# A top-1 expert layer after a scan: rounds of expert tiles that drain separately, fill rows stored from ScalarE's queue, centered w2 and b2

## What was changed

The loop over the 18 pairs becomes a loop over two rounds on TensorE, ScalarE and VectorE: within a round nothing of the next is transposed, multiplied or copied, and ScalarE normalizes all pairs of the round before it goes on. The eight fill stores are issued by ScalarE after its last first-half normalization. SyncE keeps w1 loads 12 tiles ahead in round 1 (4 before), and stores the spare blank rows after the loads of w2 and b2. VectorE sums w2 and b2 over the output channels and subtracts the mean; then the sum of residual and expert output has mean zero, and the second layer norm is `y * rstd`, without `nmr2`.

```diff
--- before.py
+++ after.py
@@ -25,6 +25,7 @@
 REST = (N + E * (P - 1)) // P - MAIN
 LISTED = [12, MAIN + REST - 12]
 PAIRS = MAIN // 2
+ROUNDS = [(DONE[1] // 2 * r, [DONE[1] // 2, PAIRS][r]) for r in range(2)]
 QUADS = [(q, q + 2) for q in range(0, PAIRS - 2, 2)] + [(PAIRS - 2, PAIRS - 1), (PAIRS - 1, PAIRS)]
 
 
@@ -37,6 +38,9 @@
 
 
 WARM = 9
+
+
+AHEAD = 12
 
 
 
@@ -97,6 +101,8 @@
         w2 = sb("w2", [P, E, H // P, C])
         b1 = sb("b1", [P, E * H // P])
         b2 = sb("b2", [P, E * C])
+        w2_sum = sb("w2_sum", [P, E * H // P])
+        b2_sum = sb("b2_sum", [P, E])
 
         RING, RING4 = 2, 4
         keep = sb("keep", [P, RING4, S])
@@ -167,7 +173,6 @@
         st2 = sb("st2", [P, MAIN + REST, 6])
         mv2 = sb("mv2", [P, MAIN + REST, 2])
         rstd2 = sb("rstd2", [P, MAIN + REST])
-        nmr2 = sb("nmr2", [P, MAIN + REST])
 
         low = ctx.enter_context(nc.psum_tensor("gate_banks", [P, 4, 512], f32))
         pre_ps, k_ps, route_ps = [low[:, 0, :], low[:, 1, :]], low[:, 2, :], low[:, 3, :]
@@ -182,6 +187,7 @@
         ld_x = sems("x_loaded", B)
         gbias_ready, half_ready, eps_ready = sem("gate_bias_ready"), sem("half_ready"), sem("eps_ready")
         cold_ready = sem("cold_ready")
+        sums_ready, w2_ready, b2_ready = sem("w2_b2_sums_ready"), sem("w2_centered"), sem("b2_centered")
         blank_ready, blank_stored, marks_ready = sem("blank_ready"), sem("spare_rows_blanked"), sem("token_numbers_ready")
         rt_dve, rt_pe = sem("router_dve"), sem("router_pe")
         norm_ready, inv_norm_ready = sem("router_norms_ready"), sem("router_inverse_norms_ready")
@@ -244,13 +250,13 @@
             sp.dma_start(router_w[:, :], router_w_d).then_inc(ld_rt, 16)
             for s in range(1, B):
                 sp.dma_start(xT[:, tok(s)], xT_d[:, tok(s)]).then_inc(ld_x[s], 16)
-            sp.wait_ge(blank_ready, 1)
-            sp.dma_start(xs_dram[SPARE:ROWS, :].rearrange("(t p) c -> p t c", p=P),
-                         blank[:, :].unsqueeze(1).to_broadcast([P, SPARE_TILES, W])).then_inc(blank_stored, 16)
             sp.wait_ge(z_done, 2)
             sp.dma_start(b1[:, :], b1_d).then_inc(ld_b1, 16)
             sp.dma_start(w2[:, :, :, :], w2_d.rearrange("e (k p) c -> p e k c", p=P)).then_inc(ld_w2, 16)
             sp.dma_start(b2[:, :], b2_d.rearrange("e c -> (e c)").partition_broadcast(P)).then_inc(ld_b2, 16)
+            sp.wait_ge(blank_ready, 1)
+            sp.dma_start(xs_dram[SPARE:ROWS, :].rearrange("(t p) c -> p t c", p=P),
+                         blank[:, :].unsqueeze(1).to_broadcast([P, SPARE_TILES, W])).then_inc(blank_stored, 16)
 
             def load_w1(i):
                 e = experts_of(ENG.SP, i, 4)
@@ -266,26 +272,25 @@
                 return sum(TB * len(b) for u, b in enumerate(UNITS) if round_of_unit(u) == r)
 
             sp.wait_ge(table_done, 1)
-            for i in range(0, DONE[1], 4):
+            load_w1(0)
+            load_w1(4)
+            sp.wait_ge(scattered[0], 16 * scatters(0))
+            load_rows(0)
+            load_w1(8)
+            load_rows(4)
+            load_rows(8)
+
+            sp.wait_ge(table_done, 2)
+            for i in range(DONE[1], DONE[1] + AHEAD, 4):
                 load_w1(i)
-            sp.wait_ge(scattered[0], 16 * scatters(0))
-            for i in range(0, DONE[1], 4):
-                load_rows(i)
-
-            sp.wait_ge(blank_stored, 16)
-            sp.wait_ge(fill_done, 1)
-            for e0 in range(0, E, 4):
-                at = load_values(ENG.SP, fill[0:1, e0:e0 + 4], SPARE - P, "an expert has at most N rows of its REG")
-                for i in range(4):
-                    sp.dma_start(xs_dram[bass.ds(at[i], P), :], blank[:, :]).then_inc(filled, 16)
-            sp.wait_ge(table_done, 2)
-            load_w1(DONE[1])
             sp.wait_ge(scattered[1], 16 * scatters(1))
             sp.wait_ge(filled, 16 * E)
-            for i in range(DONE[1], MAIN, 4):
+            sp.wait_ge(blank_stored, 16)
+            load_rows(DONE[1])
+            for i in range(DONE[1] + 4, MAIN, 4):
                 load_rows(i)
-                if i + 4 < MAIN:
-                    load_w1(i + 4)
+                if i + AHEAD - 4 < MAIN:
+                    load_w1(i + AHEAD - 4)
 
             with sp.If(rest_used(ENG.SP, sp) > (MAIN - DONE[LAST]) * P):
                 e = experts_of(ENG.SP, MAIN, REST)
@@ -376,7 +381,7 @@
             def down(q, e):
                 pe.wait_ge(gelu_done, q + 1)
                 if q == 0:
-                    pe.wait_ge(ld_w2, 16)
+                    pe.wait_ge(w2_ready, 1)
                 if q >= 2:
                     pe.wait_ge(o_read, q - 1)
                 for j in range(2):
@@ -418,18 +423,19 @@
             x_part(7)
             h_part(7)
             rank(3)
-            x_transpose(0)
-            x_transpose(1)
-            up(0)
-            for q in range(PAIRS):
-                if q + 2 < PAIRS:
-                    x_transpose(q + 2)
-                if q + 1 < PAIRS:
-                    up(q + 1)
-                if q % 2 == 0:
-                    pe.wait_ge(table_done, round_of(2 * q) + 1)
-                    e = experts_of(ENG.PE, 2 * q, 4)
-                down(q, e[2 * (q % 2):2 * (q % 2) + 2])
+            for first, end in ROUNDS:
+                x_transpose(first)
+                x_transpose(first + 1)
+                up(first)
+                for q in range(first, end):
+                    if q + 2 < end:
+                        x_transpose(q + 2)
+                    if q + 1 < end:
+                        up(q + 1)
+                    if q % 2 == 0:
+                        pe.wait_ge(table_done, round_of(2 * q) + 1)
+                        e = experts_of(ENG.PE, 2 * q, 4)
+                    down(q, e[2 * (q % 2):2 * (q % 2) + 2])
 
             with pe.If(rest_used(ENG.PE, pe) > (MAIN - DONE[LAST]) * P):
                 e = experts_of(ENG.PE, MAIN, REST)
@@ -510,8 +516,16 @@
             def normalize2(q):
                 act.wait_ge(rstd2_done, 1 + [n for n, (a, b) in enumerate(QUADS) if a <= q < b][0])
                 for i in (2 * q, 2 * q + 1):
-                    nc.scalar.activation(y[:, i, :], y[:, i, :], ACT.Identity, bias=nmr2[:, i:i + 1],
-                                         scale=rstd2[:, i:i + 1]).then_inc(y_done, 1)
+                    nc.scalar.activation(y[:, i, :], y[:, i, :], ACT.Copy, scale=rstd2[:, i:i + 1]).then_inc(y_done, 1)
+
+            def fill_up():
+
+                act.wait_ge(blank_ready, 1)
+                act.wait_ge(fill_done, 1)
+                for e0 in range(0, E, 4):
+                    at = load_values(ENG.Activation, fill[0:1, e0:e0 + 4], SPARE - P, "an expert has at most N rows of its REG")
+                    for i in range(4):
+                        act.dma_start(xs_dram[bass.ds(at[i], P), :], blank[:, :]).then_inc(filled, 16)
 
             act.dma_start(xT[:, tok(0)], xT_d[:, tok(0)]).then_inc(ld_x[0], 16)
             act.wait_ge(eps_ready, 2)
@@ -543,23 +557,25 @@
             normalize(6)
             normalize(7)
             nc.scalar.activation(warm_act[:, :], eps[:, :], ACT.Gelu)
+            fill_up()
             LAG = 5
-            copy_xT(0)
-            copy_xT(1)
-            quad_gates(0)
-            for q in range(PAIRS):
-                if q % 2 == 0:
-                    act.wait_ge(table_done, round_of(2 * q) + 1)
-                    e = experts_of(ENG.Activation, 2 * q, 4)
-                gelu(q, e[2 * (q % 2):2 * (q % 2) + 2])
-                if q + 2 < PAIRS:
-                    copy_xT(q + 2)
-                if q % 2 == 1 and q + 1 < PAIRS:
-                    quad_gates((q + 1) // 2)
-                if q >= LAG:
-                    normalize2(q - LAG)
-            for q in range(PAIRS - LAG, PAIRS):
-                normalize2(q)
+            for first, end in ROUNDS:
+                copy_xT(first)
+                copy_xT(first + 1)
+                quad_gates(first // 2)
+                for q in range(first, end):
+                    if q % 2 == 0:
+                        act.wait_ge(table_done, round_of(2 * q) + 1)
+                        e = experts_of(ENG.Activation, 2 * q, 4)
+                    gelu(q, e[2 * (q % 2):2 * (q % 2) + 2])
+                    if q + 2 < end:
+                        copy_xT(q + 2)
+                    if q % 2 == 1 and q + 1 < end:
+                        quad_gates((q + 1) // 2)
+                    if q >= first + LAG:
+                        normalize2(q - LAG)
+                for q in range(end - LAG, end):
+                    normalize2(q)
 
             with act.If(rest_used(ENG.Activation, act) > (MAIN - DONE[LAST]) * P):
                 e = experts_of(ENG.Activation, MAIN, REST)
@@ -575,8 +591,7 @@
                     last.then_inc(r_gelu, 1)
                 act.wait_ge(r_norm, 1)
                 for i in range(MAIN, MAIN + REST):
```

(52 more changed lines are left out.)

## The computation

```python
x = layernorm(x + minGRU(x))             # 8 x 512 tokens, 128 channels
logits = (x @ w_red) @ normalized(wg).T  # 8 experts
scores, idx = max(softmax(logits)), argmax(softmax(logits))
o = gelu(x @ W1[idx] + b1[idx]) @ W2[idx] + b2[idx]   # 128 -> 256 -> 128
out = layernorm(x + o * scores)          # (v - mean) / sqrt(var + 1e-5), no affine part
```

## Baseline

| | before |
|---|---|
| median of three runs | 134.28 us (133.88 to 136.61) |
| the profiled execution | 135.5 us |
| its span | 133.6 us |
| PE busy | 80.5 us (60%) |
| DVE busy | 84.4 us (63%) |
| ACT busy | 78.6 us (59%) |
| POOL busy | 72.3 us (54%) |
| output scatters on POOL (L606) | 36, 36.3 us busy |
| row scatters on POOL (L602) | 32, 32.6 us busy |

### One profiled run, no edit

How to read it: one execution, slowest core, us unless ns; L and a number is a source line. 1 busy time by engine, 2 the same in 40 slices (tenths; PEclk the granted TensorE clock), 3 DMA queues, 4 the chain that set the end, 5 groups by cost and what they waited for, 6 DMA issues and landing times.

```text
span 133.6 us, 2528 instructions
## 1 busy us (share of the span) xinstructions
PE 80.5 (60%) x509; PEld 65.8 (49%) x509; DVE 84.4 (63%) x428; ACT 78.6 (59%) x276; POOL 72.3 (54%) x81
## 2 busy tenths in 40 slices
PE   6889989597699000299950899989498940000000
PEld 2438554383298000199950899979488830000000
DVE  0549989993999792021886058989889989910000
ACT  4076798795786385056760179999699971520000
POOL 4040027287777777787100006878787878777720
PEclk9999999999779975556998569999999995555555
DMA  4895781101111598867983757777763111111100
GB/s 123 243 351 156 203 269 45 49 21 58 47 63 42 127 256 242 177 128 213 110 97 102 172 133 208 195 189 236 190 188 87 36 36 48 44 39 56 39 17 0
DMA packets 17055, 16.81 MB, mean 126 GB/s; under 512 B 2796, under 2 KB 14334, under 8 KB 17040
## 3 DMA queue, kind: packets, MB, share of 16 engines
q1 hardware_dynamic: 14432, 11.86, 36.8%
q0 software_dynamic: 2176, 4.35, 9.7%
q10 hardware_dynamic: 432, 0.44, 1.1%
HBM read 11.24 MB, written 5.66 MB: 127 GB/s over the span
## 4 chain that ended last, share of the span: by engine, by line
SPq 23%; PE 14%; issue 13%; DMA 13%; DVE 12%; POOL 11%; ACT 7%; POOLq 1%; DVEq 0%
SPq L263 10%; SPq L258 7%; POOL rows_by_expert L602 6%; POOL out_dram L606 5%; DMA rows_by_expert<-blank 5%; SPq L221 4%; DMA rows_by_expert<-rows,slot 3%; PE token_banks L328 3%; PE gate_banks L313 3%; DMA router_w<-router_w_dram 3%; DMA xg<-rows_by_expert 2%; PE token_banks L334 2%; SPq L280 2%; PE gate_banks L310 2%; ACT rows L472 2%
## 5 line engine op out<-in xcount | busy, mean ns | idle before, releaser
L606 POOL DMA_INDIRECT out_dram<-y,xg x36 | 36.3, 1009 | 27.3 <-ACT y L513 19.4
L602 POOL DMA_INDIRECT rows_by_expert<-rows,slot x32 | 32.6, 1020 | 23.3 <-DVE slot L759 11.2
L513 ACT ACTIVATE y<-y,nmr,rstd 128x128 f32<-128x128 f32 x36 | 15.5, 486 | 5.6 <-DVE nmr L856 5.6
L359 PE MATMUL gate_banks<-cf,xg 128*128 128x128 f32 x18 | 4.4, 336 | 17.4 <-DMA xg<-rows_by_expert 17.4
L864 DVE SCALAR_TENSOR_TENSOR y<-y,score,xg 128x128 f32<-128x128 f32 x36 | 11.7, 348 | 0.3
L506 ACT ACTIVATE hgT<-token_banks,b 128x128 f32<-128x128 f32 x36 | 10.2, 373 | 2.6 <-PE token_banks L370 2.6
L385 PE MATMUL gate_banks<-w,hgT 128*128 x72 | 11.2, 306 | 0.3 <-ACT hgT L506 0.2
L359 PEld LDWEIGHTS gate_banks<-cf,xg 128*128 128x128 f32 x18 | 2.4, 165 | 18.3 <-DMA xg<-rows_by_expert 9.2
L861 DVE TENSOR_TENSOR y<-gate_banks,b 128x128 f32<-128x128 f32 x18 | 5.5, 317 | 9.3 <-PE gate_banks L385 9.3
L370 PE MATMUL token_banks<-xgT,w1x 128*128 128x128 f32 x72 | 11.2, 307 | 0.0
L313 PE MATMUL gate_banks<-xT,gate_w 128*128 128x512 f32 x16 | 9.2, 658 | 3.2 <-ACT keep L465 3.2
(11 more groups left out here) (125 smaller groups left out, 190.0 us busy)
## 6 DMA issues: line engine op xcount, KB each, us to landing
w1x<-w_dram SPq DMA_DIRECT2D x36, 128.0 KB, 2.9
xg<-rows_by_expert SPq DMA_DIRECT2D x36, 68.5 KB, 2.3
xT<-xT_dram SPq DMA_DIRECT2D x7, 256.0 KB, 6.2
out_dram<-y,xg POOLq DMA_INDIRECT x36
rows_by_expert<-blank SPq DMA_DIRECT2D x8, 68.5 KB
b<-b_dram SPq DMA_DIRECT2D x1, 512.0 KB, 7.1
rows_by_expert<-rows,slot POOLq DMA_INDIRECT x32, 2.6
rows_by_expert<-blank SPq DMA_DIRECT2D x1, 479.5 KB, 8.5
```

Of the source, the lines that this page charges most:

```text
L513: nc.scalar.activation(y[:, i, :], y[:, i, :], ACT.Identity, bias=nmr2[:, i:i + 1], scale=rstd2[:, i:i + 1]).then_inc(y_done, 1)
L602: nc.gpsimd.indirect_dma_start(out=xs_dram, out_offset=bass.IndirectOffsetOnAxis(ap=slot[:, t:t + 1], axis=0), in_=rows[:, t, :], in_offse ...
L606: nc.gpsimd.indirect_dma_start(out=out_d, out_offset=bass.IndirectOffsetOnAxis(ap=token_of(i), axis=0), in_=y[:, i, :], in_offset=None, bo ...
```

## Measured

Run time went up by 3.3%.

The changed kernel took 139.09 us (median of four runs, 138.34 to 141.28), the kernel before 134.69 us on the same chip (133.88 to 136.61). The ratio is 1.033, 95% interval 1.021 to 1.045: slower, where a gain of 4% was forecast. The profiled execution took 138.34 us, its span is 136.5 us. Some executions of either kernel are disturbed and take 1.5 to 2.5% longer; ratios leave them out, and two experiments were left with too few others for a ratio.

A forecast was written before the change was run, and what follows sets the result against it. GpSimd's output scatters were taken to bound the end: first outputs near 73 us, twelve scatters to 89, about 2 us idle, 24 more from 91 to 122, span 128. Time about 128.6 us instead of 134.3, range 125.5 to 132.0.

The forecast's parts named there:

- the output scatters bound the end: GpSimd's 36 output scatter issues, 1.31 us apart from 80.7 to 126.7 us, start late, never pause and set the end.
- round 0's outputs would leave earlier: With rounds drained by themselves, the first output scatters leave near 73 us instead of 80.7, a gain of up to 8.
- The first step that failed: ScalarE's copy of pair 5, near 66.9 us, should lead to its gelu near 71.
- at most 1 us late: Issuing the fill stores keeps ScalarE to about 57 us, at most 1 us late.
- The second step that failed: ScalarE waits for the drained deviation of pairs 4 and 5, so it copies pair 6 at 77.5 us, not 74.8.
- The third: After pair 6's copy, five pairs of lag put round 1's first output near 91 us; GpSimd idles about 2 us.
- the centering is nearly free: VectorE's row sums, about 2.2 us, fall mostly into idle or waiting time; centering, about 4.5 us, into 7.28 idle us.
- The slower case that I named: Drain and fills hold ScalarE until round 1's outputs begin at 99: 99 + 31.5 + 6 = 136.5 us; slower had chance 0.03.

## Looking back

### Why the prediction was wrong

Round 0 is tile pairs 0 to 5, round 1 pairs 6 to 17. The drain is here the time from ScalarE's copy of pair 5, the last of round 0, to its copy of pair 6, the first of round 1.

The main cause of the 3.3%: the eight fill stores, issued from ScalarE's queue ahead of round 0's row loads, make those loads land in 6.3 us instead of 2.7, pair 5 is copied 3.7 us later, and the drained rounds carry that delay in full to the end. Putting the fill stores alone behind the row loads again took the landing to 2.5 us and the ratio to the kernel before from 1.033 to 1.011. With the third four w1 loads also ahead of the row loads, as before, the ratio was 0.988. In neither of those did anything else of the change move. The delay costs this only together with the drain: with the fill stores left ahead, but ScalarE's first two copies of round 1 put before its last wait of round 0, the kernel took 133.9 us beside 135.6.

- That the output scatters bound the end, about 1.3 us apart, was right. After the change 24 of them run back to back from 99.8 to 129.6 us, and the span ends 6.9 us after the last issue, as before.
- That round 0's outputs would leave earlier was right in direction: the first scatter is at 75.6 instead of 80.7, where 73 was forecast. It did not help, because the last 24 scatters, not all 36, then set the end. They wait for round 1.
- The first step that failed is that pair 5 would be copied near 66.9 us, taken over unchanged from the kernel before. It came at 70.6, 3.7 us later. I had priced the fill stores by the time that they hold ScalarE, until 57 us and "at most 1 us late", and not by what they do to the loads behind them. On ScalarE's own path they cost nothing: the last was issued by 52.8 us, and ScalarE's first copy, at 59.0, had to wait for pair 0's transpose, at 58.3, in any case. But five of the eight stores of 68.5 KB were issued when SyncE asked for round 0's first rows at 51.2, and the first transpose waited for those rows until 58.3 instead of 55.8. It is the order that slows the loads, not the queue. With the w1 loads first and the stores on ScalarE's queue, the row loads took 5.8 us behind the stores and 2.7 us ahead of them. With the stores on SyncE's queue it was 4.6 us behind them and 2.5 us ahead of them. The Trainium skill, "DMA: Bandwidth & Descriptors", "Issuing engines are not separate DMA queues", says that DMAs issued by the scalar, sync or gpsimd engine run on the same 16 DMA engines and interleave with each other. The trace agrees: loads on SyncE's queue slowed from 2.7 to 6.3 us with the stores on ScalarE's.
- The load order, which I passed over, is a part of that delay. Four w1 loads stand between the row loads of tiles 0 to 3 and 4 to 7 (53.7 to 55.6 us), so that the rows of tiles 4 to 7 are asked for only at 56.1. That costs 2.3% where the fill stores come last (1.011 with them there, 0.988 with them ahead). With the fill stores ahead the cost is not separated from noise (1.033 and 1.022, intervals overlap).
- The second step that failed is the size of the drain. I let ScalarE wait until 77.5, 10.6 us after pair 5's copy. It measured 12.8, and 13.6 with the drained rounds alone in the old kernel. VectorE takes about 2.4 us a pair there and is behind when TensorE has finished the round; ScalarE stands in line for VectorE's last deviation although pair 6 was transposed 7.7 us before. With the two copies put ahead of that wait, pair 6 was copied 5.5 us after pair 5 and the 36 scatters ran without a pause.
- The third is the time from pair 6's copy to round 1's first output: 13.5 us assumed, 16.4 measured. ScalarE normalizes pair 6 only after the gelu of pair 11, so six pairs have to pass first. In the first 6 us the granted clock was 0.51, about the lower level of 1.2 GHz, after TensorE had been nearly idle for 8 us. A part of the 2.9 us may be the clock's: this time was 15.6 and 15.8 us in the two traces of drained kernels where these 6 us had a granted clock of 0.65 to 0.67, and 16.1 to 16.7 us in the five where it was 0.50 to 0.55. No run changed the clock alone, so the 2.9 us are not divided.
- These three make up the error: 3.7 + (12.8 - 10.6) + (16.4 - 13.5) = 8.8 us, and round 1's first scatter came at 99.8 where 91 was forecast. The span followed, 136.5 us instead of 128. The remaining 2 us of the 10.5 between 128.6 and 139.1 are that the forecast put the time 0.6 us above the span, where the median lay 2.6 us above it.
- What decides the sign is the 13th scatter, round 1's first. It was at 96.6 us before, and at 99.8 after, 3.2 us too late. The first step's 3.7 us is more than that, and so are the 5.1 us of the other two together. With the fill stores alone moved back it came at 97.7 (ratio 1.011). With neither the early fill stores nor the new load order, that is with the drained rounds alone in the kernel before, it came at 94.5 and the kernel was 1.2% faster, not 4%. Without ScalarE's wait the scatters ran through, and the loss was gone with the late start still there (133.9 us beside 135.6, without a ratio).
- That the centering is nearly free was right. The 2.26 us of row sums moved VectorE by 0.4 us, and the centering ran in an idle stretch, from 50.2 to 54.7 us. With the fill stores and the loads in their old order the kernel with centering (0.988) ties with the one without (0.988). Its gain, normalizations of 396 ns instead of 486, lies off the end.
- The slower case that I named, round 1's outputs beginning at 99 us and a time of 136.5, is what happened (99.8 and 139.1; the 136.5 was in fact the sum for the span, which measured 136.5). I named the drain and the fills as its means, but thought of the fills as ScalarE's time, and gave it 3 in 100.

What stays open: how the cost divides between the fill stores and the w1 loads when both are in the way, and whether one sweep with the rest of the change beats the kernel before; its four runs took 132.9 to 135.6 us beside 134.4 to 137.6, and no interval could be given. A kernel with drained rounds, ScalarE's two copies early, and both the old load order and the fill stores behind the loads was not run.

### What to carry to other kernels

A drain between two rounds ties the end to the slowest path through the first round. In one sweep over all pairs a late start of this kind showed no loss in the medians (135.3 us beside 135.6); with the rounds drained a copy of pair 5 at 70.6 instead of 65.3 us put the last scatter at 129.6 instead of 124.4. So the first round's path has to be priced again, not taken from the old trace. A store moved to an idle queue is only off the issuing engine's path: ask what stands behind it in the same DMA engines, and put loads that something waits for ahead of it. An engine that works in order should get the next round's first copies before the last round's waits (5.5 us between the rounds here instead of 12.8).

### What was not expected of the hardware

Eight stores of 68.5 KB (0.55 MB) ahead raised the landing time of twelve loads of the same size from 2.5 us to 5.8 us, from another queue, with all else the same; the stores took 5.7 us themselves. On SyncE's own queue the loads took 4.6 us, but there they were also issued later, from 56.9 us instead of 51.9.

The drain's length was nearly constant in six of the seven traces that have one (12.8 to 13.6 us). So a delay of the first round reappeared almost whole at the end: in these six the last scatter came 58.4 to 59.2 us after pair 5's copy, whether that was at 65.3 or at 72.8 us.
